# A two-layer post-norm model on eight cores: chosen tokens alone through the feed-forward layers, norms on token rows

**Profile.** One profiled execution on the slowest core, in us unless ns is written; L12 is line 12 of the kernel. 1 busy time (PEld: TensorE's weight loads), 2 busy tenths in 40 slices (PEclk: granted clock), 3 DMA queues, 4 the chain that ended last, 5 costly groups with the idle time before them and its releaser, 6 DMA issues.

```text
span 3053.8 us, 25611 instructions; the slowest of 8 cores (3022.8 to 3053.8 us)
## 1 busy us (share of the span) xinstructions
PE 1950.4 (64%) x7838; PEld 738.2 (24%) x7838; DVE 1073.0 (35%) x1648; ACT 864.1 (28%) x1434; POOL 538.2 (18%) x556
## 2 busy tenths in 40 slices
PE   6988888626759686874146354535278695958731
PEld 2322222202323232331012121211023241423200
DVE  2333333672210000005785564445622102010165
ACT  4688787111202010112124232532111020201020
POOL 0000000150000000002663241212500000000034
PEclk9999998858879898987567686876688897979865
DMA  6110201006679898981160010110066898979702
GB/s 101 33 31 8 70 1 42 1 0 112 109 134 169 139 170 143 169 149 29 31 104 32 24 35 25 32 38 14 0 126 120 144 169 136 176 127 173 138 14 110
DMA packets 51203, 257.83 MB, mean 84 GB/s; under 512 B 4801, under 2 KB 17410, under 8 KB 23554
## 3 DMA queue, kind: packets, MB, share of 16 engines
q0 software_dynamic: 35264, 222.35, 42.8%
q1 hardware_dynamic: 15810, 33.85, 3.2%
HBM read 470.07 MB, written 12.60 MB: 158 GB/s over the span
## 4 chain that ended last, share of the span: by engine, by line
PE 40%; DMA 23%; DVE 19%; issue 7%; ACT 6%; POOL 4%; DVEq 0%; ACTq 0%; POOLq 0%; SPq 0%
PE P L713 11%; PE SL L730 10%; DMA F0W1B<-W1g 6%; DMA F1W1B<-W1g 5%; PE CX L318 5%; DMA F0W2B<-W2g 4%; DMA F1W2B<-W2g 4%; PE P L278 3%; PE SL L300 3%; DVE XR L592 2%; PE P L1007 2%; PE P L284 2%; DMA rt_bf<-RTh 2%; DVE XB L594 1%; PE CX L730 1%
## 5 line engine op out<-in xcount | busy, mean ns | idle before, releaser
L784 ACT ACTIVATE HB<-P,CP 128x512 bf16<-128x512 f32 x256 | 175.9, 687 | 1013.1 <-PE P L713 1013.0
L730 PE MATMUL SL<-HB,F1W2B 128*128 128x512 bf16 x896 | 263.9, 439 | 124.6 <-DMA F1W2B<-W2g 91.6
L730 PE MATMUL SL<-HB,F0W2B 128*128 128x512 bf16 x896 | 264.8, 440 | 110.8 <-DMA F0W2B<-W2g 88.4
L713 PE MATMUL P<-XB,F0W1B 128*128 128x512 bf16 x1024 | 256.7, 398 | 40.7 <-DMA F0W1B<-W1g 40.7
L713 PE MATMUL P<-XB,F1W1B 128*128 128x512 bf16 x1024 | 255.2, 396 | 39.5 <-DMA F1W1B<-W1g 39.2
L994 PE MATMUL SL<-XB,KTA 128*128 128x512 bf16 x256 | 86.3, 497 | 193.6 <-ACT EKb L1036 140.1
L865 DVE SCALAR_TENSOR_TENSOR F0T<-SL,CP,GBF 128x512 f32<-128x512 f32 x28 | 21.0, 750 | 536.2 <-PE CX L730 327.3
L870 DVE SCALAR_TENSOR_TENSOR F1T<-SL,CP,XR 128x512 f32<-128x512 f32 x28 | 21.0, 751 | 521.1 <-PE CX L730 316.0
L397 ACT ACTIVATE PBt<-SL 128x512 bf16<-128x512 f32 (+3 forms) x400 | 179.3, 533 | 39.3 <-PE SL L300 38.2
L278 PE MATMUL P<-XB,WQK 128*128 128x512 bf16 x512 | 157.1, 395 | 17.9 <-DMA XB<-xT 17.9
L730 PEld LDWEIGHTS SL<-HB,F1W2B 128*128 128x128 bf16 x896 | 95.1, 109 | 270.5 <-issue 198.5
(11 more groups left out here) (283 smaller groups left out, 2819.8 us busy)
## 6 DMA issues: line engine op xcount, KB each, us to landing
F0W2B<-W2g POOLq DMA_DIRECT2D x64, 1024.0 KB, 10.4
F1W2B<-W2g POOLq DMA_DIRECT2D x64, 1024.0 KB, 10.2
F0W1B<-W1g POOLq DMA_DIRECT2D x32, 1024.0 KB, 13.6
F1W1B<-W1g POOLq DMA_DIRECT2D x32, 1024.0 KB, 13.3
XR<-xT SPq DMA_DIRECT2D x8, 1024.0 KB, 10.8
RTA<-rt_bf SPq DMA_DIRECT2D x32, 256.0 KB, 2.8
OTB<-ot_bf SPq DMA_DIRECT2D x8, 1024.0 KB, 5.9
yT<-XR SPq DMA_DIRECT2D x8, 1024.0 KB, 10.2
```

The source lines that it names most:

```text
L713: mm = e.matmul(P[6 + hc % 2][:], b[:, q + c * 128:q + c * 128 + 128], k.XB[c][:, tt * 512:tt * 512 + 512], start=(c == 0), stop=(c == NC ...
L730: mm = e.matmul(P[bank][:], b[:, q + oc * 128:q + oc * 128 + 128], m.HB[:, hc * 512:hc * 512 + 512], start=(hc == 0), stop=(hc == FC - 1))
L784: e.activation(m.HB[:, hc * 512:hc * 512 + 512], P[6 + hc % 2][:], act, bias=k.CP[:, b1 + hc:b1 + hc + 1], scale=1.0).then_inc(s.h_done, 1)
```

**Timings so far.**

| | us |
|---|---|
| median of 3 runs | 3056.28 (3053.13 to 3125.51) |
| the profiled execution: its time | 3055.33 |
| its span, slowest core (3) | 3053.8 |
| the cores' spans | 3022.8 to 3053.8 |
| matmul busy (PE) | 1950.4 (64%) |
| VectorE (DVE) / ScalarE (ACT) / GpSimd (POOL) busy | 1073.0 / 864.1 / 538.2 |
| attention, 4 to 518 | 514 |
| output projection and first norm, 518 to 684 | 166 |
| first feed-forward, 684 to 1400 | 716 |
| second norm, 1400 to 1512 | 112 |
| mixing, 1512 to 2089 | 577 |
| third norm, 2089 to 2199 | 110 |
| second feed-forward, 2199 to 2922 | 723 |
| last norm and output, 2922 to 3054 | 132 |

**Computes.**

```python
# x: (8, 2048, 1024) f32; H = 16 heads of 64; hidden width 4096
x = layernorm(x + attention(x))              # causal, ALiBi slopes, + bo
x = layernorm(x + mixture_of_depths(x))      # layer 0
x = layernorm(x + time_mixing(x))            # wkv recurrence over the tokens
x = layernorm(x + selected_ffn(x))           # layer 1

def mixture_of_depths(x):                    # 1,024 of 2,048 tokens per sequence
    scores = x @ w_router
    top, idx = top_k(scores, 1024)
    h = gelu_tanh(x[idx] @ W1 + b1)
    return x.at[idx].add(sigmoid(top) * (h @ W2 + b2))

def selected_ffn(x):
    s = x @ w_r + b_r
    chosen = s > top_k(s, 1024)[-1]          # strictly above the 1,024th: 1,023 tokens
    return where(chosen, gelu(x @ W1 + b1) @ W2 + b2, x)

def time_mixing(x):                          # xx is x moved by one token
    k, v, sr = lerp(x, xx, mk) @ Wk.T, lerp(x, xx, mv) @ Wv.T, sigmoid(lerp(x, xx, mr) @ Wr.T)
    return (sr * wkv(k, v)) @ Wo.T           # wkv: running sums of exp(k) and exp(k) * v with a decay
```

**Change tried.** Nearly all functions are rewritten. In the new kernel:

- **Feed-forward.** Scores are ranked (compare each token with all others), one-hot matmuls turn ranks into row numbers, an indirect DMA gathers the 1,024 chosen rows from HBM in bf16, DMA transposes turn them to features by tokens. Two blocks of 512 chosen tokens go up; the down matmuls then yield token rows. Each weight is loaded once. Chosen rows are gathered a second time in f32, added, normed and scattered to HBM; all other rows are only scaled by one factor per token (the norm of 2x).
- **Norms** work on token rows (128 tokens by 1,024 features): sums come from accumulators of the add and of a square on ScalarE; rows go out to HBM and back between stages.
- **Attention.** Projections are ordered by the step that needs them; exponentials of full blocks of the heads without a bias are joined (1,024 columns). 20 of the 32 groups of the output projection run inside the last pair of heads.
- **Mixing.** Each block of 512 tokens is read by DMA transpose from a bf16 copy; the projection weights stay resident (no second load of R and O). The quotient and the sigmoid are taken together through logarithms and exponentials; the output projection, the row norms and the ranking run unit by unit inside the loop.

```diff
-GROUPS = 40 + 7 * 8
-def filled(n):
...
+def _wanted():
+    for hp in range(H // 2):
+        for qt in range(NTT):
+            g.append((step_no(hp, qt, 0) - 4, 0, "Q", hp, qt))
+            g.append((step_no(hp, qt, 4 * qt) - 4, 1, "K", hp, qt))
+    for tile in range(16):
+        g.append((step_no(0, tile // 4, tile) - 1, 2, "V", tile, 0))
+        g.append((step_no(4, tile // 4, tile) - 1, 2, "V", tile, 1))
...
+FIRST = 6
+IN_LOOP = 20
+WO_AT = {k: (H // 2 - 1) * STEPS + 10 + math.ceil(k * 29 / IN_LOOP) for k in range(IN_LOOP)}
...
+                elif lo == 0:
+                    ac = e.activation(pb, sl, AF.Exp, scale=0.125)
...
+def row_add(e, k, l, kk):
+    e.scalar_tensor_tensor(x, k.P[wo_bank(l, kk)], 1.0, x, ALU.mult, ALU.add,
+                           accum_out=(k.S0 if h == 0 else k.S1)[:, i:i + 1]).then_inc(s.wo_ev, 1)
+def row_square(e, k, l, i):
+    e.activation(k.JA, k.XS[l][b][:, 0:D], AF.Square, accum_out=k.QS[:, i:i + 1]).then_inc(s.sq_done, 1)
...
+    g = k.G[i % 2]
+    if i > 0:
+        w = 128 * min(i, 12)
+        e.tensor_scalar(g[:, 0:w], k.R[:, 0:w], me, None, ALU.is_ge, ALU.add,
+                        accum_out=k.CA[:, i:i + 1]).then_inc(s.g_cmp, 1)
...
+def gather_slots(e, k, l, b):
+    for q in range(4):
+        e.indirect_dma_start(out=k.XGS[l][q], out_offset=None, in_=k.XM[l][0:1536, :] if b == 0 else k.XM[l],
+                             in_offset=bass.IndirectOffsetOnAxis(ap=k.IDI[:, 4 * b + q:4 * b + q + 1], axis=0)
+                             ).then_inc(s[f"xg{q}_in"], 16)
+def turn_rows(e, k, l, b):
+    for q in range(4):
+        e.dma_start_transpose(out=k.XTS[l][b].rearrange("p (c t) -> p c t", t=512)[:, :, 128 * q:128 * q + 128],
+                              in_=k.XGS[l][q]).then_inc(s.xt_in, 16)
...
-    for tt in range(NTT):
-        up(tt, 0)
-        up(tt, 1)
-        for hc in range(FC):
-            if hc + 2 < FC:
-                up(tt, hc + 2)
...
-            down(tt, hc, (0, 1, 2, 3, 4), False)
-        for hc in range(FC):
-            down(tt, hc, (5, 6, 7), True)
+    for hc in range(FC):
+        up(0, hc)
...
+    for hc in range(FC):
+        up(1, hc)
+    for j in range(1, 8):
+        for h in range(2):
+            for hc in range(FC):
+                down(j, hc, h)
...
+def ffn_sync(e, k, l):
+    stored(e, k, l, 15)
+    plain_in(0)
+    for t in range(NT):
+        if t + 1 < NT:
+            plain_in(t + 1)
+        plain_out(t)
+        if t == 7:
+            turn_rows(e, k, l, 1)
...
+    def turned(blk, half):
+        for q in range(4):
+            r = blk * 512 + 128 * q
+            e.dma_start_transpose(out=k.XTM[:, 4 * half:4 * half + 4, 16 + 128 * q:144 + 128 * q],
+                                  in_=k.X2B[r:r + 128, 512 * half:512 * half + 512]
+                                  ).then_inc(s.xtb0_in if half == 0 else s.xtb1_in, 16)
...
+    for u in range(NU):
+        if u + NC < NU:
+            lerp(u + NC)
+        unit(u)
+        for i in tiles_at(u, 1):
+            row_moments(e, k, 1, i)
+        for kk in halves_at(u):
+            row_add(e, k, 1, kk)
+            if kk % 2 == 1:
+                row_dot(e, k, 1, kk // 2)
```

More of the change, by code:

```diff
@@ L11 @@
 BF16 = mybir.dt.bfloat16
+I32 = mybir.dt.int32
 AF = mybir.ActivationFunctionType
@@ L149, in allocate @@
[L149 to L210, removed]
@@ new lines, in allocate @@
+        self.EV = at("EV", 6144, 256)
+        self.BSP = at("BSP", 7168, 96)
+        self.WRB = at("WRB", 8192, D)
+        self.R = at("R", 12288, T)
+        self.G = [at("G0", 20480, 1920, BF16), at("G1", 24320, 1920, BF16)]
+        self.JV = at("JV", 28160, D, BF16)
+        self.OH = [at(f"OH{i}", 30208 + 1024 * i, 512, BF16) for i in range(2)]
+        self.PR = [at(f"PR{i}", 20480 + 4096 * i, D) for i in range(2)]
+        self.BOB = at("BOB", 32256, D)
+        self.XBA = at("XB", 36416, NC * T, BF16)
@@ L215 @@
+        self.E = [at(f"E{i}", 159648 + 2048 * i, 512) for i in range(2)]
+        self.AB = [at(f"AB{i}", 163744 + 4160 * i, 2 * 520).rearrange("p (a t) -> p a t", a=2) for i in range(2)]
+        self.LT = at("LT", 172064, 512)
 STEPS = 40
@@ new lines, with _plan @@
+FIRST = 6
+def _plan():
+    todo = _wanted()
+    order, filled, f = todo[:FIRST], [], 8 * FIRST
+    del todo[:FIRST]
+    for n in range(STEPS * H // 2):
+        begun = 8 * len(order) - f
+        rate = max([(begun + 8 * (i + 1)) / (max(g[0], n) - n + 1) for i, g in enumerate(todo)], default=begun)
+        f += math.ceil(rate)
+        while todo and 8 * len(order) < f:
+            ready = [g for g in todo if g[2] == "V" or n >= (g[3] - 1) * STEPS + 2]
+            if not ready:
+                f = 8 * len(order)
+                break
+            order.append(ready[0])
+            todo.remove(ready[0])
+        f = min(f, 8 * len(order))
+        filled.append(f)
+    return order, filled
@@ new lines, with at_step, wo_bank @@
+GROUPS, FILLED = _plan()
+GROUP_NO = {g[2:]: i for i, g in enumerate(GROUPS)}
+LAST_OF = [max(i for i, g in enumerate(GROUPS) if g[2] in "QK" and g[3] == hp) for hp in range(H // 2)]
+NSTEP = STEPS * H // 2
+IN_LOOP = 20
+WO_AT = {k: (H // 2 - 1) * STEPS + 10 + math.ceil(k * 29 / IN_LOOP) for k in range(IN_LOOP)}
+def at_step(n, lag, odd=None):
+    return [k for k in range(IN_LOOP) if WO_AT[k] + lag == n and (odd is None or k % 2 == odd)]
+def wo_bank(l, k):
+    if l == 0:
+        return 6 if k < IN_LOOP else k % 4
+    return 5 + k % 2 if k < 24 else k % 4
@@ L256, in attn_tensor, with xs_no, xs_prev @@
+def xs_no(l, i):
+    seq = [j % 5 for j in range(NT)] if l == 0 else [j % 3 for j in range(12)] + [3, 4, 0, 1]
+    b = seq[i]
+    before = 0 if l == 0 else [j % 5 for j in range(NT)].count(b)
+    return b, before + seq[:i + 1].count(b)
+def xs_prev(l, i):
+    b = xs_no(l, i)[0]
+    prev = [j for j in range(i) if xs_no(l, j)[0] == b]
+    return prev[-1] if prev else None
 def attn_tensor(e, k):
     s, P = k.s, k.P
-    e.wait_ge(s.const_set, 3)
     def project(i):
         g, c = i // 8, i % 8
+        kind, a, b = GROUPS[g][2:]
@@ new lines, in attn_tensor, with wo_half @@
+        for kk in at_step(n, 0):
+            if kk == 0:
+                e.wait_ge(s.g_ev, len(GROUPS))
+            wo_half(e, k, 0, kk)
+            if kk % 2 == 1 and kk // 2 >= 6:
+                count(e, k, 0, kk // 2 - 5)
+    context(*order[-1])
+def wo_half(e, k, l, kk):
+    s, i, h = k.s, kk // 2, kk % 2
+    if l == 0:
+        if kk == 0:
+            e.wait_ge(s.wo_in, 16)
+        if h == 0 and i % 4 == 0:
+            e.wait_ge(s.normed, 2 * ((H // 2 - 1) * NTT + i // 4 + 1))
+        if kk < IN_LOOP:
+            if kk > 0:
+                e.wait_ge(s.wo_ev, kk)
+        elif kk < IN_LOOP + 4:
+            e.wait_ge(s.exp_done, NSTEP)
+        else:
+            e.wait_ge(s.wo_ev, kk - 3)
+    else:
+        if kk == 0:
+            e.wait_ge(s.ot_in, 16)
+        if h == 0 and i % 4 == 0:
+            e.wait_ge(s.y_g, 8 * (i // 4 + 1))
+        if kk < 2:
+            e.wait_ge(s.d_ev, 16)
+        elif kk < 24:
+            e.wait_ge(s.wo_ev, 32 + kk - 1)
+        elif kk >= 28:
+            e.wait_ge(s.wo_ev, 32 + kk - 3)
+    for c in range(NC):
+        if l == 0:
+            lhs, rhs = k.CTX[c][:, i * 128:(i + 1) * 128], k.WO
+        else:
+            q = c * 512 + (i % 4) * 128
+            lhs, rhs = k.RWK[(i // 4) % 2][:, q:q + 128], k.OTB
+        mm = e.matmul(k.P[wo_bank(l, kk)], lhs, rhs[:, c * 1024 + h * 512:c * 1024 + h * 512 + 512],
+                      start=(c == 0), stop=(c == NC - 1))
+    mm.then_inc(s.wo_mm, 1)
@@ new lines, in count, with cnt_no, slot_mm @@
+def count(e, k, l, i):
+    s = k.s
+    e.wait_ge(s.g_cmp, NT * l + i + 1)
+    for j in range(i):
+        mm = e.matmul(k.CNT[:, j:j + 1], k.G[i % 2][:, 128 * j:128 * j + 128], k.ONE,
+                      start=(i == 1 and j == 0), stop=False, skip_group_check=True)
+    mm.then_inc(s.cnt_mm, 1)
+def cnt_no(l, i):
+    return 15 * l + i
+def slot_mm(e, k, l, b, j):
+    s = k.s
+    o = 28 * l + 12 * b + j
+    e.wait_ge(s.oh_done, o + 1)
+    for q in range(4):
+        mm = e.matmul(k.SLOT[b][:, 2 * q:2 * q + 2], k.OH[o % 2][:, 128 * q:128 * q + 128], k.IDP[:, j, :],
+                      start=False, stop=False, skip_group_check=True)
+    mm.then_inc(s.oh_mm, 1)
@@ L361, in attn_scalar, with rows_tail_tensor @@
+def rows_tail_tensor(e, k, l):
+    q0 = IN_LOOP // 2 if l == 0 else 11
+    counts = {10: (5, 6), 11: (7,), 12: (8, 9), 13: (10,), 14: (11,)} if l == 0 else {12: (9,), 13: (10,), 14: (11,)}
+    for q in range(q0, NT):
+        wo_half(e, k, l, 2 * q)
+        wo_half(e, k, l, 2 * q + 1)
+        for i in counts.get(q, ()):
+            count(e, k, l, i)
+    for j in range(12):
+        slot_mm(e, k, l, 0, j)
 def attn_scalar(e, k):
@@ new lines, in rows_tail_scalar @@
+def rows_tail_scalar(e, k, l, scaled, squared, normed):
+    for q in range(squared, NT + 1):
```

(329 more changed lines are left out.)

1430 lines of the change are left out of this document (665 added, 765 removed).

**Outcome.** The kernel now needs 29.6% less time.

| | before | after |
|---|---|---|
| median | 3058.59 us (10 runs) | 2156.53 us (10 runs, 2142.39 to 2195.63) |
| ratio, 95% interval | | 0.7036 (0.7012 to 0.7060) |
| span of the profiled execution, slowest core | 3053.8 | 2143.6 |
| matmul / VectorE / ScalarE / GpSimd busy | 1950 / 1073 / 864 / 538 | 1269 / 752 / 713 / 350 |

The time is 902 us shorter, outside the forecast range (1,570 to 1,840). The busy time by stage of the new kernel, in the columns of the earlier trace rows: attention until the output projection begins; the row stage up to the first feed-forward matmul; first feed-forward; hand-over; 15 units of mixing; the rest of the mixing with its row stage; second feed-forward and end.

The account below looks back on a forecast made before the run. Feed-forward was the largest term, with matrix-engine and DMA limits close and both cut; VectorE was to bind the mixing. 495 + 80 + 290 + 45 + 395 + 80 + 290 + 25 = 1,700; predicted 1,690 us, range 1,570 to 1,840.

Parts of the forecast that it names:

- attention, projection, row stage: Start of the kernel: 495 us for attention with part of the output projection, then an exposed tail of about 80 us.
- first feed-forward: First feed-forward layer: 290 us for 1,024 chosen tokens, about 1,060 matmuls and 16 weight loads, where a stage took 716.
- hand-over and start of the mixing: Between the first feed-forward layer and the mixing: 45 us exposed, plus 25 us to fill the mixing.
- mixing and its row stage: Mixing: 32 units in 370 us, then an exposed tail of 80 us; the mixing took 577 us before.
- second feed-forward and end: Last part of the kernel: 290 us for the second feed-forward layer and 25 us exposed at the end.
- the exposed row stages of about 80 us: After attention and after the mixing: only last rows, ranks, gather and transposes stay exposed, about 80 us each.
- The forecast's way to end slower: About 350 added row transfers, gathers and transposes run unhidden at 5.4 us each, adding 1,890 us; about 3,500; slower: 0.01.
- Fewer tokens: Both feed-forward layers: 1,024 chosen tokens in place of 2,048, the largest term, about 850 us saved for the two.
- the 268 us forecast at 0.253 us each: Each feed-forward stage: about 1,060 matmuls for the chosen tokens, at the earlier kernel's pace per matmul.
- the 25 us forecast: Each feed-forward stage: stalls at the hand-overs, 25 us within its 290 us.
- VectorE binds, as forecast: Mixing: VectorE sets the pace, 32 units in 370 us.
- The 11.5 us of the forecast: VectorE time per mixing unit: two lerps at 1.22 us, two scans at 1.28 us, a difference, three products, row work.

**Why the prediction was wrong.**

The direction was right, and so was the place of the largest gain; but the kernel took 2,156.53 us where 1,690 were forecast, 466 more, and one step carries most of it. The forecast's stretches (they add up to 1,700) stand below beside those measured in the changed kernel, and in the same kernel when each tile's 128 router scores, turned by a 32x32 block transpose, go to HBM as 4 pieces of 128 bytes in place of 128 pieces of 4 bytes.

| stretch, us | forecast | changed kernel | scores in 4 pieces |
|---|---|---|---|
| attention, projection, row stage | 495 + 80 | 848 | 671 |
| first feed-forward | 290 | 323 | 320 |
| hand-over and start of the mixing | 45 + 25 | 66 | 69 |
| mixing and its row stage | 370 + 80 | 563 | 420 |
| second feed-forward and end | 290 + 25 | 344 | 342 |
| sum | 1,700 | 2,144 | 1,822 |

**The step that failed: the exposed row stages of about 80 us, after attention and after the mixing.** The forecast counted last rows, ranks, gather and transposes there, and put no price on the way the router scores take: each tile of 128 tokens writes its 128 scores to HBM, one 4-byte piece from each partition, side by side in 512 bytes, and the sync queue waits before it reads them back. That write took 17.1 us (median), 32 times, and the queue waited for it 478 us in all, with rows, ranking and gathers behind. The first and the fourth row of the table are 273 and 113 us above the forecast; with the 4 pieces they lose 177 and 143. The write of the scores is the main cause of the distance to the forecast, shown in three ways: with the exchange left out (values loaded ahead are ranked in place of the scores) the time is 1788.27 us; with the same scores written as 4 pieces of 128 bytes it is 1823.24 us, and both lie in the forecast range; with an extra, useless write of 128 pieces side by side added to the kernel with 4 pieces it goes back to 2239.82 us, while the same extra write with its pieces 4,096 bytes apart gives 1836.91 us.

**The forecast's way to end slower had the right shape and the wrong size.** It had some 350 row transfers, gathers and transposes of 5.4 us each follow one another unhidden and the kernel end at about 3,500 us (its own terms, 1,890 on top of 1,700, make 3,590). The transfers did queue up one behind another in the row stages, but the row transfers themselves were not the reason: a row store of 514 KB took 18.4 us beside the small pieces and 5.2 us with the exchange left out. Issuing the read-back one tile later, so that nothing waits directly behind the small write, gave 2127.69 us: the wait moved to the row stores, from 100 to 229 us.

**Fewer tokens: right as the largest term, a little small.** With two of four token tiles through both feed-forward layers of the old kernel, which also halves its weight loads, 632 us are saved, of 902 in all. So fewer tokens, with the loads that go with them, are most of the measured gain; all else that was rewritten is worth about 270 us net, after the score writes have taken back 333. Each feed-forward stage was forecast at 290 us and the first took 323, by two misses that partly cancel. The matmuls were faster than the 268 us forecast at 0.253 us each: 1,040 large ones at 0.226 us (256 of the second block took 57.84 us) are 235 us. The stalls were larger than the 25 us forecast: 39 and 45 us, and 37 and 46 in the kernel with 4 pieces, whose matrix engine's timeline shows them (start, length, idle time before and what ended it):

```profile
768.11 56.89 PE L1008 MATMUL SL<-XTB,W 128*128 128x512 bf16 x256 [36.56 <-DMA XTB<-XG]
...
870.93 0.58 PE L1020 MATMUL CX<-B2HL,CB 2*128 2x512 bf16 x1 [45.94 <-DVE B2HL L1101]
```

The first is the transposed second block of chosen rows, which the sync queue issues after eight of the sixteen tiles of rows that are only scaled; the second the output bias, which VectorE prepares only after all sixteen. Neither was taken apart by a run.

**Mixing: VectorE binds, as forecast, but only at first.** In the first 145 us VectorE is busy 139 us and begins 15 units, 9.7 us each. The 11.5 us of the forecast included the row work, and the first nine of these units have none: they start 9.1 us apart, and the last five, with the adds of the output projection, 11.3 us apart, close to the forecast. In the 418 us behind them, where waits for the score writes stand on the chain, VectorE is busy 198 us, and with 4 pieces 205 of 280, so there it no longer binds; the excess of the stage lies in that part.

**What stays open.** Even with 4 pieces the time up to the first feed-forward matmul is 671 us where 575 were forecast, and with the exchange left out it is 681: what is left there is not the price of the exchange. Attention's last context matmul starts at 549 (at 622 in the changed kernel) where attention was forecast to take 495, so some 54 us belong to attention and some 42 to the row stage behind it. The matrix engine stands idle for the weights of the output projection, loaded from 449 to 472 into the place of the projection weights, for 6 us:

```profile
471.75 3.57 PE L428 MATMUL P<-WO,CTX 128*128 128x512 bf16 x8 [5.98 <-DMA WO<-Woh]
```

Behind attention, transfers on the chain are slow while the first weight loads of the feed-forward run, with 4 pieces a score write of 26 us at 564 and without the exchange a row load of 29 us at 563. No run took this apart.

**What to carry to other kernels.**

Price a chain through HBM by its pieces and where they land, not by its bytes alone: here a column of one element per partition, stored to consecutive addresses, took 19.2 us to land against 2.9 us for the same pieces 4,096 bytes apart, and a 32x32 block transpose ahead of it, which turns 128 pieces into 4, saved 333 us. When a queue's wait stands on the chain, look whether the DMA engines are busy during it; here, where they were idle during a write awaited alone, reordering mostly moved the wait (2127.69 us). And a rewrite that puts several stages into one queue needs a row of its own in the sum for the queue's smallest round trip, times the number of tiles.
